# Attention values stored to DRAM and reloaded in strips, layer norm and routing spread over the attention steps, expert weights read by contiguous quarters

**Profiler page.** One profiled execution on the slowest core, in us unless ns is written; L12 is line 12 of the kernel. 1 busy time (PEld: TensorE's weight loads), 2 busy tenths in 40 slices (PEclk: granted clock), 3 DMA queues, 4 the chain that ended last, 5 costly groups with the idle time before them and its releaser, 6 DMA issues.

```text
span 862.9 us, 26998 instructions
## 1 busy us (share of the span) xinstructions
PE 734.4 (85%) x10391; PEld 598.5 (69%) x10392; DVE 495.0 (57%) x1362; ACT 351.1 (41%) x653; POOL 405.4 (47%) x539
## 2 busy tenths in 40 slices
PE   1768568888888889888888699999999999999785
PEld 0656346565666656655556489999999999997554
DVE  7355896676676756676657534444444444344665
ACT  0333124444444444445444333434434344343453
POOL 2577005353434444434434235565666565564234
PEclk9965569999999989999999989999999999998998
DMA  9255935554546464545555577777777777782769
GB/s 263 88 155 155 293 99 141 136 154 124 144 137 169 131 159 119 165 126 148 135 144 136 136 211 214 214 215 213 223 221 220 213 220 207 200 236 83 200 182 284
DMA packets 163830, 151.27 MB, mean 175 GB/s; under 512 B 30296, under 2 KB 131800, under 8 KB 163704
## 3 DMA queue, kind: packets, MB, share of 16 engines
q1 hardware_dynamic: 149536, 128.37, 55.0%
q0 software_dynamic: 8640, 17.97, 6.2%
q10 hardware_dynamic: 5528, 3.20, 1.4%
HBM read 91.69 MB, written 57.70 MB: 173 GB/s over the span
## 4 chain that ended last, share of the span: by engine, by line
PE 64%; DVE 10%; issue 10%; DMA 5%; another core or an unknown queue 4%; POOL 2%; ACT 2%; ACTq 2%; SPq 1%; DVEq 0%; POOLq 0%
PE ps L564 16%; PE ps L577 14%; PE ps L512 5%; PE ps L456 4%; PE ps L449 4%; PE ps L433 3%; PE ps L411 3%; DVE mx L769 3%; PE ps L495 2%; PE ps L395 2%; PE ps L488 2%; PE ps L550 2%; PE ps L540 2%; PE ps L525 2%
## 5 line engine op out<-in xcount | busy, mean ns | idle before, releaser
L769 DVE TENSOR_REDUCE mx<-ps 128x8 f32<-128x1024 f32 x128 | 156.8, 1225 | 127.0 <-PE ps L456 95.4
L1001 POOL DMA_INDIRECT slots_x<-xn,pos x128 | 127.9, 999 | 203.8 <-DVE mx L769 187.6
L924 ACT ACTIVATE PT<-ps 128x1024 f32<-128x1024 f32 x128 | 131.2, 1025 | 220.2 <-PE ps L495 188.7
L945 ACT ACTIVATE hb<-ps,b1b 128x256 f32<-128x256 f32 x284 | 117.7, 471 | 172.5 <-PE ps L564 151.1
L1007 POOL DMA_INDIRECT chosen_y<-xn,to x142 | 138.2, 973 | 53.9 <-issue 29.7
L564 PE MATMUL ps<-xn 128*128 128x256 f32 x568 | 153.8, 414 | 0.0
L577 PEld LDWEIGHTS ps<-xn,hb 128*128 128x128 f32 x1136 | 139.1, 193 | 1.8
L564 PEld LDWEIGHTS ps<-xn 128*128 128x128 f32 x568 | 139.4, 328 | 0.6
L577 PE MATMUL ps<-xn,hb 128*128 128x128 f32 x1136 | 138.1, 275 | 0.0
L512 PE MATMUL ps<-PT,V 128*32 128x64 f32 (+1 forms) x3072 | 89.7, 249 | 2.2 <-issue 2.2
L456 PE MATMUL ps<-QK 48*64 48x128 bf16 x2048 | 68.0, 227 | 19.2 <-issue 19.1
(11 more groups left out here) (124 smaller groups left out, 962.4 us busy)
## 6 DMA issues: line engine op xcount, KB each, us to landing
xn<-in_w SPq DMA_DIRECT2D x142, 256.0 KB
QK<-stack SPq DMA_DIRECT2D x128, 192.0 KB
stack<-sp SPq DMA_DIRECT2D x64, 192.0 KB
slots_x<-hb SPq DMA_DIRECT2D x22, 426.0 KB, 5.2
xn<-slots_x SPq DMA_DIRECT2D x71, 132.0 KB
stack<-sp SPq DMA_DIRECT2D x64, 128.0 KB
xn<-chosen_y SPq DMA_DIRECT2D x32, 256.0 KB, 4.9
xn<-in_b SPq DMA_DIRECT2D x71, 64.0 KB
```

What stands on the lines that cost most here:

```text
L769: e.tensor_reduce(mo[:, :, :, c, t], ps[:, 0:2, :].rearrange("p g (h k) -> p g h k", k=P), AX.X, ALU.max, negate=True).then_inc(v_mx, 1)
L924: e.activation(PT[:, u % 2, :], ps[:, 2:4, :].rearrange("p c k -> p (c k)"), ACT.Exp, scale=SCALE).then_inc(a_exp, 1)
L945: e.activation(hb[:, s, c, :], ps[:, 2 * s + c // 2, (c % 2) * SL:(c % 2 + 1) * SL], ACT.Gelu, bias=b1b[:, i % NW, c:c + 1]).then_inc(a_ge ...
L1001: e.indirect_dma_start(out=Xs, out_offset=bass.IndirectOffsetOnAxis(ap=pos[:, n, u:u + 1], axis=0), in_=xn[:, u, :], in_offset=None).then_ ...
```

**Old kernel.**

| | before |
|---|---|
| median of three runs | 868.92 us |
| the profiled execution: its time / its span | 864.95 us / 862.9 us |
| TensorE matmul busy (PE) | 734.4 us, 85% |
| TensorE weight load busy (PEld) | 598.5 us, 69% |
| VectorE (DVE) / ScalarE (ACT) / GpSimd (POOL) | 57% / 41% / 47% |
| DMA moved | 151.27 MB, mean 175 GB/s |
| chain that ended last | PE 64%, DVE 10%, issue 10%, DMA 5% |

**Computes.**

```python
xn = layernorm(x)                                   # over the 128 channels
q, k, v = split(xn @ Wqkv.T); q, k = rope(q), rope(k)
scores = q @ k.T / sqrt(8), kept where j <= i and i - j <= 64
y = softmax(scores) @ v;  attn = y @ Wproj.T + bproj
gates = xn @ gate_w.T + gate_b;  weights, indices = top_k(gates, 2); weights = softmax(weights)
for e in range(8):
    w_e = sum(weights * (indices == e))
    ffn += w_e * (gelu(xn @ w1[e] + b1[e]) @ w2[e] + b2[e])
return x + attn + ffn
```

**Modification.** One product per token tile, of 136 columns (128 for the values and 8 for the gates, interleaved as 16 + 1 for each pair of heads), takes the place of the three value strips per batch and of the product for the gates. ScalarE spreads the values into a staging tile Vt, one DMA writes them to DRAM (Vd, 384 f32 for each token), and three DMAs per batch read the strips from there into V. Layer norm goes in groups of 6 tiles, transposes and the new product in batches of 3, one group for every four steps, from step -22 to about step 22; routing runs at steps 18 to 27, with its counts in bank 6, and unit 0 no longer waits for it. Scatters begin at step 28 where they began at step 1. The inputs of later groups are loaded step by step. In the expert units w2 is loaded so that partition p of quarter c holds hidden channel 128c+p, w1's quarters are then contiguous, and b1 is transposed once and kept in DRAM. The transposes of the attention output move to later in their steps.

```diff
-GR = (0, 4, 8, 16, 24, 32, 40, 48, 56, 64)
+GR = (0,) + tuple(range(4, NT + 1, 6))
+BT = (0, 2) + tuple(range(4, NT + 1, 3))
 NG = len(GR) - 1
+NB = len(BT) - 1
...
+ROUTE = 18
...
-    order = [("stats", 0), ("norm", 0), ("turn", 0), ("stats", 1), ("norm", 1), ("turn", 1)]
-    first = ((), (("turn_o", -5),), (), (("proj", -7),))
-    middle = ((("add", 20), ("vevac", 0), ("mput", 4), ("out", -4), ("residual", -8)),
-              (("hi", 19), ("norm_y", -5), ("mget", 3)), (("rest", 18), ("msplit", 6), ("yT", -6)),
-              (("rope", 21), ("mid", 17)))
-    late = ((("turn_qk", 20), ("lo", 16)), (("turn_y", -5), ("write", 15)), (("qk", 22),),
-            (("load", 13), ("turn_m", 5), ("values", 1)))
+    order = [("stats", 0), ("norm", 0), ("turn", 0), ("xt", 0), ("turn", 1), ("xt", 1), ("vg", 0), ("vput", 0), ("vstore", 0),
+             ("stats", 1), ("norm", 1), ("vg", 1), ("vput", 1), ("vstore", 1), ("apply", 1)]
+    middle = ((("add", 20), ("mput", 4), ("out", -4), ("residual", -8)), (("hi", 19), ("mget", 3)),
+              (("rest", 18), ("norm_y", -6)), (("rope", 21), ("yT", -7), ("mid", 17)))
+    late = ((("turn_qk", 20), ("lo", 16)), (("turn_o", -5), ("msplit", 7), ("write", 15), ("vload", 3)),
+            (("qk", 22), ("turn_y", -6)), (("load", 13), ("proj", -7), ("turn_m", 5)))
+    def norm_middle(q):
+        i, k = divmod(q - FIRST, 4)
+        for n, what in ((2 * i + 2, ("", "xt", "vput", "")[k]), (2 * i + 3, ("", "", "", "xt")[k]),
+                        (2 * i + 1, ("vput", "", "", "")[k])):
+            if what and 2 <= n < NB:
+                order.append((what, n))
+        if q == ROUTE + 5 or q == ROUTE + 6:
+            order.append(("route", q - ROUTE - 1))
+    def norm_late(q):
+        i, k = divmod(q - FIRST, 4)
+        for n, what in ((2 * i + 2, ("turn", "vg", "vstore", "")[k]), (2 * i + 3, ("", "", "turn", "vg")[k]),
+                        (2 * i + 1, ("vstore", "", "", "")[k])):
+            if what and 2 <= n < NB:
+                order.append((what, n))
+        if k == 1 and i + 2 < NG:
+            order.extend([("stats", i + 2), ("norm", i + 2)])
+        if k == 2 and i + 2 < NG:
+            order.append(("apply", i + 2))
+        if (q - FIRST) % 2 == 0 and 4 + (q - FIRST) // 2 < NG:
+            order.append(("xload", 4 + (q - FIRST) // 2))
+        if q - FIRST in (4, 5, 6):
+            order.append(("bias", q - FIRST - 4))
+        if q == ROUTE + 4 or q == ROUTE + 5:
+            order.append(("count", q - ROUTE - 4))
+        if ROUTE <= q < ROUTE + 4 or ROUTE + 7 <= q < ROUTE + 10:
+            order.append(("route", q - ROUTE - (q > ROUTE + 3)))
...
-    routed = 2 * (NG - 2) + 1 + 8 + FIRST
+    routed = ROUTE + 10
...
+    Vd = nc.dram_tensor("values", (NT * P, 384), f32).ap()
...
+    b1t = nc.dram_tensor("bias_1", (NE, P, 4), f32).ap()
...
-        wq_s = sb("wq_s", [P, 384])
+        wq_s = sb("wq_s", [P, 256])
+        wv_s = sb("wv_s", [P, NE, 17])
...
+        Vt = sb("Vt", [P, 2, 3, 8, 48])
...
+        def bank(n):
+            return (7, 4)[n] if n < 2 else 6 - n % 2
...
+                elif what == "vstore":
+                    n = a[0]
+                    u0, m = BT[n], BT[n + 1] - BT[n]
+                    e.wait_ge(a_vp, n + 1)
+                    e.dma_start(Vd.rearrange("(t p) c -> p t c", p=P)[:, u0:u0 + m, :],
+                                Vt[:, n % 2, 0:m, :, :].rearrange("p t n s -> p t (n s)")).then_inc(d_vs[n % 2], 16)
+                elif what == "vload":
+                    b = a[0]
+                    for n in range(NB):
+                        if BT[n] <= 2 * b < BT[n + 1] or BT[n] <= 2 * b + 1 < BT[n + 1]:
+                            e.wait_ge(d_vs[n % 2], 16 * (n // 2 + 1))
+                    if b >= NV:
+                        e.wait_ge(e_pv, 4 * (b - NV) + 4)
+                    for w in range(3):
+                        r0 = 256 * b + 64 * w
+                        e.dma_start(V[:, b % NV, w, :, :].rearrange("p n s -> p (n s)"),
+                                    Vd[r0:r0 + P, :]).then_inc(d_vl[b % NV], 16)
...
-                    e.dma_start(w2b[:, s, :], w2[bass.ds(v, 1), :, :].rearrange(
-                        "a (p c) d -> p (a c d)", c=4)).then_inc(d_ew[s], 16)
+                    e.dma_start(w2b[:, s, :].rearrange("p (c d) -> p c d", c=4), w2[bass.ds(v, 1), :, :].rearrange(
+                        "a (c p) d -> p (a c) d", c=4)).then_inc(d_ew[s], 16)
...
-                    e.dma_start(b1b[:, s, :], b1[bass.ds(v, 1), :].rearrange("a (p c) -> p (a c)", c=4)).then_inc(
+                    e.dma_start(b1b[:, s, :], b1t[bass.ds(v, 1), :, :].rearrange("a p c -> p (a c)")).then_inc(
...
-                elif what == "gates":
-                    g = a[0]
-                    u0, u1 = GR[g], GR[g + 1]
-                    e.wait_ge(d_c, LOADS_C)
-                    if g:
-                        e.wait_ge(v_gate, g)
-                    e.wait_ge(a_xt, u1 // 4)
-                    for u in range(u0, u1):
-                        k = e.matmul(ps[:, 3, (u - u0) * NE:(u - u0 + 1) * NE], xnT[:, u * P:(u + 1) * P], gw_s[:],
-                                     start=True, stop=True, skip_group_check=True)
-                    k.then_inc(e_gate, 1)
-                elif what == "route" and a[0] == 4:
+                    n = a[0]
+                    B = bank(n)
+                    e.wait_ge(d_i, 16)
+                    for sem, v in {4: b4, 5: b5, 6: b6, 7: b7}[B]:
+                        e.wait_ge(sem, v)
+                    for u in range(BT[n], BT[n + 1]):
+                        e.wait_ge(*xn_ready(u))
+                        j = u - BT[n]
+                        k = e.transpose(ps[:, B, j * P:(j + 1) * P], xn[:, u, 0:P], identf)
+                    k.then_inc(e_xt, 1)
+                elif what == "vg":
+                    n = a[0]
+                    B = bank(n)
+                    e.wait_ge(v_wv, 2)
+                    e.wait_ge(a_xt, n + 1)
+                    for u in range(BT[n], BT[n + 1]):
+                        j = u - BT[n]
+                        k = e.matmul(ps[:, B, j * 136:(j + 1) * 136], xnT[:, u * P:(u + 1) * P],
+                                     wv_s[:].rearrange("p n c -> p (n c)"), start=True, stop=True, skip_group_check=True)
+                    k.then_inc(e_vg, 1)
...
-                elif what == "values":
-                    b = a[0]
-                    c0 = 2 * b * P
-                    for sem, v in b6:
-                        e.wait_ge(sem, v)
-                    e.wait_ge(a_xt, b // 2 + 1)
-                    for w in range(3):
-                        k = e.matmul(ps[:, 6, w * P:(w + 1) * P], xnT[:, c0 + 64 * w:c0 + 64 * w + P], wq_s[:, 256:384],
-                                     start=True, stop=True, skip_group_check=True)
-                    k.then_inc(e_v, 1)
-                    b6 = [(a_v, b + 1)]
...
-                        e.wait_ge(v_gate, NG)
-                        e.wait_ge(v_rt, 18)
                         e.wait_ge(d_one, 32 * NQ)
...
-                        e.wait_ge(a_v, b + 1)
+                        e.wait_ge(d_vl[b % NV], 48 * (b // NV + 1))
...
-                    wv = w1b[:, i % NW, :].rearrange("p (f c) -> p f c", c=4)
...
-                        k = e.matmul(ps[:, 2 * s + c // 2, (c % 2) * SL:(c % 2 + 1) * SL], wv[:, :, c],
+                        k = e.matmul(ps[:, 2 * s + c // 2, (c % 2) * SL:(c % 2 + 1) * SL], w1b[:, i % NW, c * P:(c + 1) * P],
                                      xsT[:, i % 3, :], start=True, stop=True, skip_group_check=True)
...
+                    e.wait_ge(e_vg, n + 1)
                     e.wait_ge(d_c, LOADS_C)
                     e.tensor_tensor(G[:, u0 * NE:u1 * NE].rearrange("p (t e) -> p t e", e=NE),
-                                    ps[:, 3, 0:(u1 - u0) * NE].rearrange("p (t e) -> p t e", e=NE),
-                                    gb_s[:].unsqueeze(1).broadcast_to((P, u1 - u0, NE)), ALU.add).then_inc(v_gate, 1)
...
+                        e.wait_ge(v_gate, NB)
+                        for i in range(2):
+                            e.wait_ge(d_vs[i], 16 * (NB // 2))
...
+                    vo = Vt[:, n % 2, 0:m, :, :].rearrange("p t n (a s) -> p (t n) a s", s=16)
+                    vi = ps[:, bank(n), 0:m * 136].rearrange("p (n c) -> p n c", c=17)[:, :, 0:16]
+                    e.activation(vo[:, :, 0:3:2, 0:8], vi.rearrange("p n (a s) -> p n a s", s=8),
+                                 ACT.Copy).then_inc(a_vp, 1)
...
-                elif what == "vevac":
-                    b = a[0]
-                    e.wait_ge(e_v, b + 1)
-                    e.wait_ge(p_init, 2)
-                    if b >= NV:
-                        e.wait_ge(e_pv, 4 * (b - NV) + 4)
-                    vo = V[:, b % NV, :, :, :].rearrange("p w n (a s) -> p (w n) a s", s=16)
-                    e.activation(vo[:, :, 0:3:2, 0:8], ps[:, 6, 0:384].rearrange("p (n a s) -> p n a s", a=2, s=8),
```

(126 more changed lines are left out.)

65 lines of the change are left out of this document (28 added, 37 removed).

**Effect.** Run time went up by 4.6%.

The changed kernel takes 906.62 us (median of 10 runs, 902.75 to 910.42) against 867.15 us (median of 10 runs). The ratio is 1.046, with a 95% interval of 1.0423 to 1.0498: slower by some 40 us, where 50 us less were forecast.

A forecast was written before the change was run, and what follows sets the result against it. The start was taken as bound by a chain from engine to engine, attention and experts by TensorE; gains of 37 + 2 + 13 = 52 us turn 868.9 into 817 us, 8 times in 10 between 790 and 846 us.

The forecast's parts named there:

- The earlier start: Start, up to the first product with the values: from 124.95 to about 88 us, a gain of 37 us.
- The attention beside layer norm: In the attention: 7 us new product, 7 us transposes, perhaps 8 us routing and waits; net gain about 2 us.
- The values: In the attention: strips took 24 us of TensorE in 32 batches; the new product needs two thirds as many passes.
- The experts: First product in 71 expert units: 1.98 to 1.8 us with contiguous quarters, a gain of 13 us.
- the values' trip through DRAM: In the attention: strip traffic may delay maxima and stacked queries 2 us per batch, 64 us lost, about 881 us.

**Why the prediction was wrong.**

The main cause of the 40 us: layer norm and routing were not cheaper beside the attention than ahead of it. Run beside it, they let the attention begin 11.9 us earlier (unit 1 at 113.1 and not 125.0 us; units are counted from 0 and marked by the start of their exponential), and units 1 to 104 then took 420.9 us in place of 362.6 us. With only the first step and the start of the routing moved so that all the groups come ahead of unit 0, the same changed kernel took 364.7 us for these units, and began them at 163.1 us. The loss in these units has two halves: 28.0 us in units 1 to 33, beside layer norm and routing, and 30.3 us in units 33 to 104, into which the scatters are pressed.

**The earlier start was over-estimated: 37 us forecast, 14.6 us measured.** The prediction put the first product with the values at about 88 us, by taking the routing and two to three groups of eight tiles, at 17 us each, off the start. The product came at 110.3 us (124.9 us before). The price of a group was misread: the two groups whose gates start 17 us apart (at 51.57 and 68.65 us; the prediction takes these starts for ends) have a third between them, at 60.13 us. Groups of eight came 8.3 to 9.6 us apart. Groups of six in the changed kernel come 14.5 to 16.1 us apart, since there is one for every four steps where there was one for every two. And 22 steps of the one list that all engines follow stand ahead of unit 0 in both kernels: the change takes work out of them, but no step. Sixteen of them, from 52.60 to 114.58 us, took 62 us. Where the steps hold nothing of the attention (all groups moved ahead of unit 0), groups of six came 9.9 us apart.

**The attention beside layer norm was priced as engine time, and it is in part a matter of order.** The prediction added 14 us of TensorE work and 8 us for routing and new waits, and set them against what the values give back. In units 1 to 33 TensorE was busy 105.3 of 141.3 us, at a granted clock of 0.86 (1.0 is the 2.4 GHz level), where it had been busy 98.8 of 113.3 us at 0.94: 6.5 us more of work, 28.0 us more of time. A batch of four units takes 11.5 us when neither scatters nor layer norm run (measured in the kernel before with its scatters begun at step 28), and 18.5 us with layer norm beside it (changed kernel, units 4 to 28, no scatters yet): 7 us per batch. All engines take their steps in one fixed order, so a ScalarE that waits 2.70 us for GpSimd's iterations also holds back the exponential behind it, and a TensorE that waits 3.13 us for transposed tiles holds back the scores. Putting the statistics one group further ahead, with the same work, won 9 us; so the chain is part of it, but not all. What holds the rest is open.

**The scatters were left out of the sum.** The prediction has no term for them. They are not free: in one run of the kernel before, with the scatters begun late, a batch took 11.5 us without them and 15.6 us with 1.7 per unit, and TensorE was busy 96% and 82% of these stretches. The change moves the routing, and with it the start of the scatters, from step 1 to step 28, and the same 128 fall on 76 units in place of 103. That alone cost 20 us in the kernel before (880.4 against 860.6 us), +33.8 us in units 33 to 104 and -18.4 us ahead of them; in the changed kernel these later units are 30.3 us slower. With all groups ahead of unit 0 the changed kernel's scatters begin at step 8, 1.3 per unit, and a batch (units 36 to 88) took 13.8 us; with 1.7 per unit it took 15.3 us. Layer norm took the place beside the first units that the scatters had used.

Set against 11.5 us per batch, the changed kernel's units 1 to 33 took 141.3 us, 49 us more than eight such batches, and units 33 to 104 took 279.6 us, 75 us more than 17.75 of them. In the kernel before these sums were 21 and 45 us, both with scatters.

**The moved steps were not priced.** The change also runs the transposes of the attention's output and the projection behind them later in their steps. These positions alone made the kernel before 15 us slower (875.7 against 860.6 us), with TensorE idle 14.4 us ahead of the transposes of y and 5.1 us ahead of the projection. In the changed kernel the same two waits are 17.8 and 8.4 us. With all groups ahead of unit 0 they are 21.3 and 5.1 us, and yet units 1 to 104 took 364.7 us, 2 us more than before the change; so what they cost net of what the values give back is little there, and their own price in the changed kernel was not run.

**The values.** The prediction had 24 us of TensorE for the strips and two thirds of that for the new product. In the profiles all strips took 30.8 us and all new products 28.8 us, with 128 matmuls in place of 192 but 382 ns for each in place of 295. What the sum left out is the product for the gates, which is gone too: it took 21.9 us, ahead of the attention. In the last 24 units, beside the combination and the stores, a batch takes 11.1 us and not 11.6 us (mean of the last five, one profile each).

**The experts were right in kind: 13 us forecast, 7.6 us measured in this profile.** Across the profiles the stage took 280 to 286 us with contiguous quarters (five) and 292 to 294 us without (three), so 13 us is not ruled out. With contiguous quarters the first product's weight loads fell from 328 to 193 ns and TensorE's time in its matmuls from 153.8 to 136.3 us. The costliest groups of the changed kernel:

```profile
L628 PE MATMUL ps<-xn 128*128 128x256 f32 x568 | 136.3, 383 | 0.0
...
L628 PEld LDWEIGHTS ps<-xn 128*128 128x128 f32 x568 | 103.7, 193 | 11.4
```

Some of the 17.5 us became idle time: TensorE was busy 90 of 90 us in the experts before, and 97.4 of 100 us now. The Trainium skill says in TensorE: Matmul & The Clock Gate, section LDWEIGHTS (loading the stationary operand), that a weight load's time goes by the number of columns. Here the number stayed at 128 and the time fell by 41% with the stride, so for these f32 weights the stride counts as well.

**The rival that was named, the values' trip through DRAM, was not the cause.** With 17 of its 31 MB taken away (8 rows of each strip loaded in place of 128) the kernel took 897.2 us, a ratio to the kernel before of 1.0422 where the changed kernel has 1.046, with intervals that overlap, and units 1 to 104 stayed at 419.7 us (420.9 us). The Trainium skill says in SBUF — State Buffer, section SBUF: two separate sides, that engines and DMA reach SBUF by ports of their own and cannot contend; this run does not contradict it.

**What to carry to other kernels.**

Work that is moved beside a busy stage is to be priced by the waits that it puts into each engine's order, not by its busy time: here TensorE was busy 6.5 us longer in a stretch that grew by 28.0 us. Before a group's price is read from the distance of two rows, make sure that no third lies between them, and count the steps that are left ahead of the stage. Ask also what the moved work displaces: a producer that ends later presses its consumers, here the scatters, into fewer steps. And before the work of an engine that is busy less than half of the time is left out of a sum, compare a stretch with its work and one without.

**What the runs showed of the hardware that was not expected.**

While GpSimd issues indirect DMAs, the signal that TensorE's scores are done came 1.06 to 3.29 us after the start of their last matmul (20 of the 21 score groups between 300 and 400 us of the changed kernel whose last matmul started during a scatter), and 0.23 to 0.32 us after it otherwise. The trace does not show what holds it, nor whether the matmul itself is late, and no run was made on that alone.

A write of 24 KB of maxima to DRAM took 4.9 to 6.0 us to land beside the value stores and layer norm, in the chains of the two runs with the statistics one group further ahead; ScalarE's next loads waited for it in order.
